# First batch's attention centred by products on its own 64x64 blocks, second norm's variance from ScalarE squares

**Profiler page.** The page is one execution under the profiler, slowest core; times in us unless marked ns, Lnnn a source line. Parts: engine busy times, 40 slices in busy tenths (PEclk is TensorE's granted clock), DMA queues, the critical chain, the costliest instruction groups (busy, mean ns, idle before and its releaser), DMA issues.

```text
span 102.5 us, 1624 instructions; the slowest of 8 cores (100.7 to 102.5 us)
## 1 busy us (share of the span) xinstructions
PE 94.2 (92%) x500; PEld 48.5 (47%) x500; DVE 67.5 (66%) x243; ACT 36.8 (36%) x89; POOL 49.3 (48%) x54
## 2 busy tenths in 40 slices
PE   6869789999999999999999999999999999999920
PEld 6769678878536235333245334323533333324910
DVE  0069897997876999679439895573219616527691
ACT  0053533332886605034970205123412580520240
POOL 2050408303702999997500970956905389655000
PEclk9999999999999999999999999999999999999998
DMA  1958970000000000000000000000000000200002
GB/s 33 196 174 160 261 278 9 6 0 0 0 0 0 0 0 6 0 3 0 3 0 0 0 3 0 0 6 0 0 0 0 0 0 0 109 0 0 0 3 102
DMA packets 2059, 3.47 MB, mean 34 GB/s; under 512 B 385, under 2 KB 1282, under 8 KB 1922
## 3 DMA queue, kind: packets, MB, share of 16 engines
q1 hardware_dynamic: 1474, 2.86, 10.5%
q10 hardware_dynamic: 576, 0.50, 1.7%
HBM read 2.84 MB, written 0.52 MB: 33 GB/s over the span
## 4 chain that ended last, share of the span: by engine, by line
PE 75%; DVE 14%; DMA 4%; issue 3%; ACT 1%; DVEq 0%
PE hid L1100 29%; PE py L1115 15%; PE m L1115 13%; DMA embed_w<-in_tok_w 4%; PE m L1076 2%; PE m L1064 2%; DVE xn L750 2%; DVE h L721 2%; DVE res L953 2%; PE hid L985 1%; DVE halves L728 1%; PE py L1012 1%; PE m L1012 1%; PE m L1149 1%; PE m L1040 1%
## 5 line engine op out<-in xcount | busy, mean ns | idle before, releaser
L820 DVE SCALAR_TENSOR_TENSOR hg<-hid,nb,gt 128x512 f32<-128x512 f32 x35 | 25.5, 746 | 20.0 <-PE hid L1100 10.7
L409 POOL TENSOR_TENSOR hg<-rl,gt 128x512 f32<-128x512 f32 x21 | 26.4, 1278 | 13.8 <-ACT rl L519 10.8
L1100 PE MATMUL hid<-xs,w1f 64*128 64x512 f32 x128 | 32.8, 619 | 0.2 <-DVE hg L820 0.2
L519 ACT ACTIVATE rl<-hid,per_row_sb 128x512 f32<-128x512 f32 x21 | 14.4, 687 | 30.0 <-PE hid L1100 29.1
L1100 PEld LDWEIGHTS hid<-xs,w1f 64*128 64x128 f32 x128 | 11.1, 185 | 18.1 <-issue 12.5
L1115 PE MATMUL py<-hg,w2f 128*64 128x512 f32 (+1 forms) x72 | 16.5, 578 | 0.0
L1115 PE MATMUL m<-hg,w2f 128*64 128x512 f32 (+1 forms) x72 | 14.6, 530 | 0.0
L976 PE MATMUL m<-ones 128*128 128x128 f32 x72 | 11.9, 318 | 1.0 <-POOL ones L317 1.0
L976 PEld LDWEIGHTS m<-ones 128*128 128x128 f32 x72 | 10.6, 222 | 1.5 <-POOL ones L317 1.0
L1115 PEld LDWEIGHTS py<-hg,w2f 128*64 128x64 f32 x72 | 4.6, 136 | 9.2 <-issue 7.8
L1115 PEld LDWEIGHTS m<-hg,w2f 128*64 128x64 f32 x72 | 4.4, 136 | 9.3 <-issue 9.1
(11 more groups left out here) (150 smaller groups left out, 113.4 us busy)
## 6 DMA issues: line engine op xcount, KB each, us to landing
w1f<-in_w SPq DMA_DIRECT2D x1, 1024.0 KB, 9.3
w2f<-in_w SPq DMA_DIRECT2D x1, 512.0 KB, 7.2
xin<-in_patches ACTq DMA_DIRECT2D x1, 256.0 KB, 4.7
pos_in_sb<-in_pos SPq DMA_DIRECT2D x1, 256.0 KB, 5.1
xin<-in_patches SPq DMA_DIRECT2D x1, 256.0 KB, 2.7
out<-res SPq DMA_DIRECT2D x1, 256.0 KB, 2.0
out<-res SPq DMA_DIRECT2D x2, 128.0 KB, 1.8
fixed_sb<-in_fixed ACTq DMA_DIRECT2D x1, 140.0 KB, 3.7
```

The lines of the kernel that those rows point to most:

```text
L409: nc.gpsimd.tensor_tensor(hg[g % HRING][:, :], relued(g)[:, :], gt[k][n][:, :], ALU.mult).then_inc(gated_pool, 1)
L519: nc.scalar.activation(relued(g)[:, :], hid[g % GROUP][:, :], ACT.Relu, bias=b1s[:, c:c + 1]).then_inc(relu_done, 1)
L820: nc.vector.scalar_tensor_tensor(hg[g % HRING][:, :], hid[g % GROUP][:, :], nb1[:, c:c + 1], gt[k][n][:, :], ALU.max, ALU.mult).then_inc(g ...
L1100: nc.tensor.matmul(hid[(g + n) % GROUP][:, :], w1f[rows, pair_of(c)], xs[k][rows, :], start=True, stop=True).then_inc(s_done, 1)
```

**Starting point.**

| what | us |
|---|---|
| median of 3 runs | 104.28 (104.06 to 104.41) |
| the profiled execution's own time | 104.31 |
| its span on the slowest core (core 5) | 102.5 |
| spans of all cores | 100.7 to 102.5 |
| TensorE busy in the span | 94.2 (92%) |
| VectorE, GpSimd, ScalarE busy | 67.5, 49.3, 36.8 |

**Computes.**

```python
h = tok(x)                                   # 1024 x 64 per batch
n = (h - mean(h)) / sqrt(var(h) + eps)       # first norm
# per head: k = ln_k(n), v = ln_v(n), kv = k.T @ v / N
h2 = h + (n @ kv + n)                        # attention with its residual
xn = (h2 - mean(h2)) / sqrt(var(h2) + eps)   # second norm
logits = xn @ gate_w + gate_b                # 16 experts, best 2
y = xn + moe(xn)
out = h2 + (y - mean(y)) / sqrt(var(y) + eps) * gamma + beta
```

**Change tried.** The attention matrix of the first batch gets each row's mean taken off within its 64x64 block, so that attention plus the centred `h` (`hcen`) has a mean of zero in each block of 64 channels. `h2[0]` is then centred, its variance is the mean of its squares, which ScalarE computes and VectorE sums, and each half is normalised by one product with a broadcast factor. The means are restored afterwards for the residual: TensorE multiplies the turned tokens by the rows' means, ScalarE copies the result, GpSimd adds it and the mean of `h` to `h2[0]`. The dummy products are put elsewhere. The second batch keeps the old way. Declarations of buffers and semaphores are left out below.

```diff
         turned_bank, kv_bank, keys_bank = (hid[3], m[0]), (py, m[2]), (hid[1], py)
+        means_bank = hid[3]
...
             nc.gpsimd.memset(b2f[:, :], 0.0).then_inc(zero_ready, 1)
+            nc.gpsimd.memset(own_rows[:, :], 0.0).then_inc(own_ready, 1)
+            nc.gpsimd.memset(am[0][:, :], 0.0).then_inc(am_zero, 1)
+            pool.wait_ge(own_ready, 1)
+            pool.wait_ge(am_zero, 1)
+            for n in range(2):
+                nc.gpsimd.memset(own_rows[n * C:(n + 1) * C, n:n + 1], 1.0).then_inc(own_ready, 1)
+            pool.wait_ge(own_ready, 3)
...
 
+            def restore_means():
+
+                pool.wait_ge(h_ready, 2)
+                pool.wait_ge(hcen_first_ready, 2)
+                nc.gpsimd.tensor_tensor(mean_h[:, :], blocks(h[0])[:, :, 0], blocks(hcen[0])[:, :, 0],
+                                        ALU.subtract).then_inc(mean_h_ready, 1)
+                pool.wait_ge(means_copied, 1)
+                pool.wait_ge(rstd1_ready, 1)
+                nc.gpsimd.tensor_tensor(offsets[:, :], attention_means[:, :], rstd1[0][:, :], ALU.mult).then_inc(offsets_ready, 1)
+                pool.wait_ge(mean_h_ready, 1)
+                pool.wait_ge(offsets_ready, 1)
+                nc.gpsimd.tensor_tensor(offsets[:, :], mean_h[:, :], offsets[:, :], ALU.add).then_inc(offsets_ready, 1)
+                pool.wait_ge(offsets_ready, 2)
+                pool.wait_ge(h2_centred, 2)
+                pool.wait_ge(xn_ready, 2)
+                nc.gpsimd.tensor_tensor(blocks(h2[0]), blocks(h2[0]), per_block(offsets), ALU.add).then_inc(h2_restored, 1)
+
             def add_beta(k):
-                pool.wait_ge(h2_ready, TILES * (k + 1))
+                if k == 0:
+                    pool.wait_ge(h2_restored, 1)
+                else:
+                    pool.wait_ge(h2_ready, 2)
...
                     bias_sums()
-                if g == 21:
+                if g == 19:
+                    restore_means()
+                if g == 25:
...
 
-            def root_again(k, half):
+            def square_again(half):
+                act.wait_ge(h2_centred, half + 1)
+                nc.scalar.activation(sq2[:, half_of(half)], h2[0][:, half_of(half)], ACT.Square).then_inc(sq2_ready, 1)
+
+            def root_of_squares(half):
+
                 its = its_blocks(half)
-                act.wait_ge(stats_ready, 2 * k + half + 1)
-                nc.scalar.activation(std2[k][:, its], stats2[k][:, its, 1], ACT.Sqrt, bias=epsc[:, 0:1]).then_inc(std2_ready, 1)
+                act.wait_ge(ss2_ready, half + 1)
+                nc.scalar.activation(std2[0][:, its], ss2[:, its], ACT.Sqrt, bias=epsc[:, 0:1],
+                                     scale=1.0 / C).then_inc(std2_ready, 1)
+
+            def root_again(half):
+                its = its_blocks(half)
+                act.wait_ge(stats_ready, half + 1)
+                nc.scalar.activation(std2[1][:, its], stats2[1][:, its, 1], ACT.Sqrt, bias=epsc[:, 0:1]).then_inc(std2_ready, 1)
+
+            def mean_rows_of_attention():
+
+                act.wait_ge(row_sums_ready, 1)
+                act.wait_ge(own_ready, 3)
+                nc.scalar.activation(mean_rows[:, :], own_rows[:, :], ACT.Copy,
+                                     scale=row_sums[:, 0:1]).then_inc(mean_rows_ready, 1)
+
+            def copy_means():
+                act.wait_ge(means_done, 1)
+                nc.scalar.activation(attention_means[:, :], means_bank[:, 0:T], ACT.Copy).then_inc(means_copied, 1)
...
             square_heads(1, 1)
+            mean_rows_of_attention()
+            square_again(0)
+            square_again(1)
+            root_of_squares(0)
+            root_of_squares(1)
+            copy_means()
             copy_ht(1)
-            root_again(0, 0)
-            root_again(0, 1)
...
                 dve.wait_ge(fixed_in, 16)
-                nc.vector.tensor_tensor(chunks(am[k]), twice(keys_bank[k][:, 0:C]), chunks(mask_n), ALU.mult).then_inc(am_ready, 1)
-
-            def add_attention(k, half):
-
-                banks = attention_bank[k]
-                dve.wait_ge(attended, (half + 1, 3)[k])
-                dve.wait_ge(rstd1_ready, k + 1)
+                if k == 1:
+                    nc.vector.tensor_tensor(chunks(am[1]), twice(keys_bank[1][:, 0:C]), chunks(mask_n), ALU.mult).then_inc(am_ready, 1)
+                    return
+                nc.vector.scalar_tensor_tensor(chunks(plain_am), twice(keys_bank[0][:, 0:C]), 1.0 / C, chunks(mask_n),
+                                               ALU.mult, ALU.mult, accum_out=row_sums[:, :]).then_inc(row_sums_ready, 1)
+                dve.wait_ge(row_sums_ready, 1)
+                dve.wait_ge(am_zero, 1)
+                for n in range(2):
+                    its = slice(n * C, (n + 1) * C)
+                    last = nc.vector.tensor_scalar(am[0][its, its], plain_am[its, its], float(C), row_sums[its, 0:1],
+                                                   ALU.mult, ALU.subtract)
+                last.then_inc(am_ready, 1)
+
+            def add_attention(half):
+
+                banks = attention_bank[1]
+                dve.wait_ge(attended, 3)
+                dve.wait_ge(rstd1_ready, 2)
                 for t in range(half * T // 2, (half + 1) * T // 2):
-                    bank = banks[t * len(banks) // T]
-                    first = t % (T // len(banks)) * C
-                    last = nc.vector.scalar_tensor_tensor(h2[k][:, block_of(t)], bank[:, first:first + C],
-                                                          rstd1[k][:, t:t + 1], h[k][:, block_of(t)], ALU.mult, ALU.add)
+                    last = nc.vector.scalar_tensor_tensor(h2[1][:, block_of(t)], banks[0][:, block_of(t)],
+                                                          rstd1[1][:, t:t + 1], h[1][:, block_of(t)], ALU.mult, ALU.add)
                 last.then_inc(h2_ready, 1)
 
-            def statistics_of_halves(k, half):
-                dve.wait_ge(h2_ready, 2 * k + half + 1)
+            def add_centred_attention(half):
+
+                bank = attention_bank[0][half]
+                dve.wait_ge(attended, half + 1)
+                dve.wait_ge(rstd1_ready, 1)
+                dve.wait_ge(hcen_first_ready, 2)
+                for i, t in enumerate(range(half * T // 2, (half + 1) * T // 2)):
+                    last = nc.vector.scalar_tensor_tensor(h2[0][:, block_of(t)], bank[:, block_of(i)],
+                                                          rstd1[0][:, t:t + 1], hcen[0][:, block_of(t)], ALU.mult, ALU.add)
+                last.then_inc(h2_centred, 1)
+
+            def sum_squares_again(half):
+                dve.wait_ge(sq2_ready, half + 1)
+                nc.vector.tensor_reduce(ss2[:, its_blocks(half)], blocks(sq2)[:, its_blocks(half)], AX_X,
+                                        ALU.add).then_inc(ss2_ready, 1)
+
+            def statistics_of_halves(half):
+                dve.wait_ge(h2_ready, half + 1)
                 for t in range(half * T // 2, (half + 1) * T // 2):
-                    last = nc.vector.bn_stats(halves[k][:, t, :], h2[k][:, block_of(t)])
+                    last = nc.vector.bn_stats(halves[1][:, t, :], h2[1][:, block_of(t)])
                 last.then_inc(halves_ready, 1)
 
-            def statistics(k, half):
-                dve.wait_ge(halves_ready, 2 * k + half + 1)
+            def statistics(half):
+                dve.wait_ge(halves_ready, half + 1)
                 for t in range(half * T // 2, (half + 1) * T // 2):
-                    last = nc.vector.bn_aggr(stats2[k][:, t, :], halves[k][:, t, :])
+                    last = nc.vector.bn_aggr(stats2[1][:, t, :], halves[1][:, t, :])
...
 
+            def normalise_again(half):
+                its = its_blocks(half)
+                dve.wait_ge(rstd2_ready, half + 1)
+                nc.vector.tensor_tensor(blocks(xn[0])[:, its], blocks(h2[0])[:, its],
+                                        rstd2[0][:, its].unsqueeze(2).to_broadcast([P, T // 2, C]), ALU.mult).then_inc(xn_ready, 1)
+
             def shift_again():
                 dve.wait_ge(rstd2_ready, 4)
                 nc.vector.scalar_tensor_tensor(shift2[1][:, :], stats2[1][:, :, 0], -1.0, rstd2[1][:, :],
                                                ALU.mult, ALU.mult).then_inc(shift2_ready, 1)
-
-            def normalise_again(half):
-                dve.wait_ge(rstd2_ready, half + 1)
-                for t in range(half * T // 2, (half + 1) * T // 2):
-                    last = nc.vector.tensor_scalar(xn[0][:, block_of(t)], h2[0][:, block_of(t)], stats2[0][:, t, 0:1],
-                                                   rstd2[0][:, t:t + 1], ALU.subtract, ALU.mult)
-                last.then_inc(xn_ready, 1)
...
             sum_squares(1, 0)
-            add_attention(0, 0)
-            statistics_of_halves(0, 0)
-            statistics(0, 0)
-            add_attention(0, 1)
-            statistics_of_halves(0, 1)
```

(57 more changed lines are left out.)

**Outcome.** Run time went up by 2.1%.

The changed kernel took 106.9 us (median of four, 106.15 to 107.91; two more runs took 105.59 and 106.53) against 104.3 us before: a ratio of 1.021, interval 1.012 to 1.030. It was forecast at 102.9. Ratios and intervals leave out runs in which one die (cores 0 to 3, or 4 to 7) was over 1% longer than the other at a lower clock, or which took over 1.5% more than the fastest of the same kernel; of the changed kernel 105.59, 106.83 and 106.97 are left, and the profiled execution, 106.15, is not among them. In those three the lowest mean clock of a core was 0.963, 0.945 and 0.946, so it fell in them too.

The account below looks back on a forecast made before the run. It took the kernel, where changed, to be bound by the first batch's chain of small operations from attention matrix to gate logits; logits 1.5 us earlier, restoring nothing or 0.1, so 104.28 less 1.4 is 102.9, range 102.4 to 103.9.

Parts of the forecast that it names:

- The new matrix costs 0.5 to 0.6 us more: First batch's attention matrix: one fused product with row sums and two 64x64 subtractions replace one operation, 0.5 to 0.6 us more.
- The rest of the front gets shorter: First batch, add passes to gate logits: cheaper statistics; second half normalised near 21.2 instead of 22.6, logits 1.5 us earlier.
- the front's time would reach the end: Behind the gate logits TensorE is full with real work nearly to the end, so the front's saving should reach it.
- GpSimd's restoring of the means costs nothing, or 0.1: GpSimd's loop: some 2 us of restoring, off the chain, needed only for the residual; counted as nothing, or 0.1.
- The way to slower: TensorE idle before first sum of squares: lower clock adds up to 3.6 us, near 106.4; chance of slower 0.07.
- a row of 4.2 us: Profile row cited against a clock fall: a stretch with 0.97 us of idle time ran at 1.00.

**Why the prediction was wrong.**

It forecast a gain of 1.4 us, to 102.9, with a chance of 0.07 for slower; the kernel lost 2.6 (a ratio of 1.021, interval 1.012 to 1.030; timed once more beside the kernel before, 1.010, interval 0.996 to 1.025).

**The main cause.** The new first attention matrix ends in two small VectorE subtractions, 64x64 each. They started while GpSimd ran its 1.07 us centring of the second batch and then its 1.04 us bias products, and each waited for the GpSimd operation beside it: together 1.73 us. TensorE had nothing to do meanwhile, idled 1.66 us, and in that stretch or just behind it its granted clock fell from 1.00 to 0.50 (2.4 to 1.2 GHz) on three of the eight cores of the profiled execution. On the slowest core the way from the attention products to the logits took 8.10 us instead of the 5.43 of a core that kept its clock: 2.67 us. With only that idle stretch filled by five more dummy products, the subtractions as slow as ever, the kernel took 104.81 against 104.89 us; with GpSimd kept idle until the matrix was written, the subtractions took 0.51 us and the kernel 103.4 and 103.6 in two runs beside 104.4 to 105.5 before. The kernel before with only this new matrix put in was 2.5% slower than without it; there the wait itself, 1.78 us, was most of the loss, and a fall cost only 0.5.

**Point by point.**

1. *The new matrix costs 0.5 to 0.6 us more.* This is the step that failed first. On a core whose clock held the way from the matrix to the attention products was 2.12 us (14.03 to 16.15) against 0.35 before: 1.77 more. With GpSimd idle it was 0.91 (15.57 to 16.48), 0.56 more: the operations were priced rightly, the collision was left out. The timeline of before already had GpSimd's centring at 15.79 to 16.86 and the bias products from 16.82, right where the longer matrix (from 15.84) was to stand.
   The Trainium skill's page "SBUF — State Buffer", section "Who interferes with whom", says that VectorE and GpSimd share a pair of ports, which `tensor_scalar` can take in its faster mode, and that the second to issue then "fully blocks". This trace agrees: both subtractions ended within 0.05 us behind a GpSimd operation. The runs show who waits for whom, not the port itself.
2. *The rest of the front gets shorter.* Right. From the attention products to the logits 7.65 us before (16.19 to 23.84) became 5.43 where the clock held: 2.22 saved. With the 0.56 this would have been 1.66 earlier logits, where 1.5 was forecast. That the front's time would reach the end held as well: from the start of the logits to the end of the span the eight cores took 78.7 to 78.8 us before and 79.0 to 79.1 in the changed kernel, with a fall behind the matrix or without; the 0.3 more belongs to the next point.
3. *GpSimd's restoring of the means costs nothing, or 0.1.* From the logits to the expert product behind the second batch's transposes the changed kernel took 28.33 us, 27.94 before: 0.39 more. The restoring, off the chain itself, pushed one of GpSimd's expert tiles onto a VectorE operation of 128x8 for the second batch, which then took 0.52 us instead of 0.17; ScalarE's normalising, the second batch's transposes and the expert product behind them came later by that and a little more. With the restoring moved behind GpSimd's next tiles, the operation took 0.17 again and 0.31 of the 0.39 came back.
   The same section of the Trainium skill's page says that a VectorE operation with two inputs in SBUF also contends with a GpSimd operation that reads SBUF; the 128x8 operation has two such inputs, and 0.52 against 0.17 agrees.
4. *The way to slower: the clock falls in an idle stretch.* The mechanism was named and its price (up to 3.6 us, which on 102.9 gives 106.5, not 106.4) was of the size of the 2.67 measured, but it was looked for ahead of the first sum of squares, where TensorE in the end hardly idled (6.79 of 7.00 us busy from 17 to 24 us on a core whose clock held), and dismissed by a row of 4.2 us that held 0.97 us of idle time and kept 1.00. Those 0.97 us were one idle stretch of 1.00 us (up to 13.23), which is a precedent for the half a microsecond that was looked at, but not for 1.66. Past the kernel's first 4 us, the longest idle stretch on the eight cores of before was 1.36 us. The chance of 0.07 rested on point 1.

**The sum.** Where the clock holds, the change gains 2.22 and loses 1.77 and 0.39: 0.06 us, and with the idle stretch filled the measured ratio was indeed 0.999 (0.995 to 1.003). A core whose clock falls adds up to 2.67 (0.8 on another core, where the clock was back sooner), and the metric takes the slowest of eight. Without both collisions the gain is 2.22 less 0.56 and 0.08, or 1.58; that kernel measured 0.988 (0.978 to 0.997), some 1.3 us.

**What stays open.** Seven of the 56 core records (the six traces of the changed kernels and experiments, and the one of before) show another fall, between 7 and 16 us, ahead of the place that was changed; it came in all six, whether the later stretch was filled or not, and on none of the eight cores of before. Each of the seven came in or behind an idle stretch of TensorE of 1.45 to 3.56 us, in which it waited for the input patches to be loaded or for the embedding weights. Of the 49 records without this fall six had such a stretch there too, of 1.45 to 2.43 us, and 43 had none above 1.40. So these falls go with the wait for loaded data. Mean clocks down to 0.962 in later runs of the kernel before suggest that it has them as well, but no trace of those was at hand. For runs without a trace it also stays open which of the two falls they had.

**What to carry to other kernels.**

Before a VectorE operation is put on the critical path, look in the timeline at what GpSimd runs at that moment: an operation of 0.2 us can take as long as the GpSimd operation beside it has left, and the same holds for an operation that is only moved in time, or beside which GpSimd's work is moved. Not every operation waits: the fused product ahead of the subtractions, which reads one of its inputs from PSUM, took 0.29 us beside GpSimd's centring and 0.29 with GpSimd idle. Ask of each new wait of TensorE how long it is in one piece: the row that was to rule the fall out held one of 1.00 us, and the new one was 1.66. If the time is that of the slowest of many cores, a fall that hits one core in three is paid in nearly every run. Filling such a wait with dummy products is a cheap test of whether the clock is the cause.

**What the runs showed of the hardware that was not expected.**

Each of 24 core records with the long subtractions (the changed kernel twice, the two-step matrix alone) has an idle stretch of TensorE of 1.03 to 1.90 us ahead of the attention products, and in 9 of them the clock fell to 0.50 in it or within a microsecond behind it, for 3 to 7 us; in those 9 the stretch was 1.66 to 1.90 us. In 32 records with a stretch of 0.55 us or less (the kernel before, the stretch filled, GpSimd waiting, and GpSimd waiting with the later restoring) it never fell there. Which cores fall is not told by the length: with the same 1.66 or 1.67 us in one execution of the changed kernel, three cores fell and four did not. What a fall costs depends on what follows: 2.5 to 2.7 us or 0.8 to 0.9 in the changed kernel, by how long it lasted, and 0.5 in the kernel before with the two-step matrix.
